# A fused convolution and expert layer: the first batch normalised by load groups, centring from the batch boundary on, 64x64 transposes, and squares of x1 on GpSimd

### What is the reference?

```python
x = x + conv_ref(_ln_c(x), ...)     # xc = (x - mean_c) * rstd_c;  xn = group_norm(xc, 8 groups)
                                    # xc + w2 @ relu(w1 @ xn + b1) + b2
t = _to_tokens(x)                   # (B, 16384, 64)
t = t + ffn_ref(_ln_t(t), ...)      # logits = z @ gate.T; softmax over the tokens; top 8 of each expert
                                    # pooled rows -> two layers with gelu -> scatter-add at the picked tokens
x = _from_tokens(t, x)
```

### What was edited?

- The first batch is centred by load groups: its sums go to st2, with a mean for each group, and its jobs alternate between the banks of bc and of cv. The loads of the second batch wait for one group each.
- Of later batches the first two load groups are summed in steps 5 and 7 of the iteration before last, the others in step 2; the mean is made for each half of the batch, and the C jobs start in step 0.
- The group norm of the next batch moves from the boundary into step 7; the boundary is gone, and steps run from 0 to 7.
- A unit's 8 transposes of 128x128 become 16 that read 64 partitions each, into the two banks that logits use as well (tl); one eviction of 1024 columns takes the place of two of 512. The logits wait for that eviction, and the next transposes for the eviction of the logits.
- The squares of x1 are made by GpSimd (`tensor_tensor` multiply) and not by ScalarE, between its additions, whose order a table (ADDS_AT) gives.

```diff
-L_JOBS = {(1, 1): 0, (1, 2): 1, (4, 1): 2, (4, 2): 3}
-C_JOBS = {(1, 3): 0, (2, 0): 1, (2, 1): 2, (2, 2): 3, (3, 0): 4, (3, 1): 5, (3, 2): 6, (4, 0): 7}
-S_JOBS = {(5, 1): 0, (5, 2): 1, (5, 3): 2, (6, 0): 3, (6, 1): 4, (6, 2): 5, (7, 0): 6, (7, 1): 7}
+C_JOBS = {(0, 1): 0, (0, 2): 1, (0, 3): 2, (1, 1): 3, (2, 3): 4, (3, 0): 5, (3, 1): 6, (3, 2): 7}
+S_JOBS = {(4, 2): 0, (4, 3): 1, (5, 1): 2, (5, 2): 3, (5, 3): 4, (6, 1): 5, (6, 2): 6, (6, 3): 7}
+L_JOBS = {(1, 2): 0, (1, 3): 1, (2, 0): 2, (2, 2): 3}
...
-TOP_AT = {2: 0, 3: 1, 5: 2, 6: 3}
-LATE_ADDS = (6, 7)
+TOP_AT = {2: 0, 3: 1, 4: 2, 5: 3}
+ADDS_AT = {4: (0,), 5: (1, 2), 6: (3, 4), 7: (5, 6), 0: (7,)}
...
-        pt, lgp, st1, st2 = banks("pt"), banks("lgp"), banks("st1"), banks("st2")
+        tl, st1, st2 = banks("tl", 2), banks("st1"), banks("st2")
+        lgp, pt = tl[:, 0:CH], tl[:, CH:2 * CH]
+        first_banks = [bc, cv]
...
-            sp.wait_ge(sumx_done, 1)
             for m in range(NG):
+                sp.wait_ge(sumx_done, m + 1)
                 load(1, m, 1)
...
-            def tokens(b, par, u, sl):
+            def tokens(b, par, u):
                 pe.wait_ge(x1_done, NU * b + u + 1)
-                wait(pe, tok_done, NCH * b + 2 * u + sl)
-                for k in range(4):
-                    mm = pe.transpose(pt[:, P * k:P * k + P], unit(xs[par], u)[:, 4 * sl + k:UN:8], ident[:])
+                wait(pe, tok_done, NU * b + u)
+                wait(pe, lcopy_done, NU * b + u)
+                for k in range(8):
+                    for h in range(HALVES):
+                        r = slice(C * h, C * h + C)
+                        mm = pe.transpose(tl[:, CH * h + C * k:CH * h + C * k + C], unit(xs[par], u)[r, k:UN:8], ident[r, r])
                 mm.then_inc(t_done, 1)

             def logits(b, par, u):
-                pe.wait_ge(x1_done, NU * b + u + 1)
-                wait(pe, lcopy_done, NU * b + u)
+                pe.wait_ge(tok_done, NU * b + u + 1)
...
+            def step(it, s):
+                par, n = it % 2, it + 1
+                conv, p1 = it < NB, n < NB
+                b, u = (it, s - 1) if s else (it - 1, NU - 1)
+                if conv:
+                    conv1(it, par, s)
+                if b >= 0:
+                    tokens(b, b % 2, u)
+                spread_at(it, (s, 0))
+                if s == NU - 1 and p1:
+                    norm_sums(n)
+
+                if s % 2 == 0 and b >= 0 and s != 2:
+                    if s == 4 and p1:
+                        xc_square_sums(n, 3)
+                    x1_sums(b, b % 2, u // 2)
+                if s == 2 and p1:
+                    x_sums(n, 2)
+                    x_sums(n, 3)
+                if s % 2 == 1 and s >= 3:
+                    x1_square_sums(it, (s - 3) // 2)
+                if s == 1 and p1:
+                    xc_square_sums(n, 0)
+                if not p1 and s in PAIR_AT:
+                    spread_pixels(PAIR_AT.index(s))
+                spread_at(it, (s, 1))
+                if conv:
+                    conv2(it, s)
+                if s == NU - 1 and p1:
+                    norm_bias(n)
+                if b >= 0:
+                    logits(b, b % 2, u)
+                spread_at(it, (s, 2))
+
+                if s == 0 and b >= 0:
+                    x1_square_sums(b, NG - 1)
+                if s == 2:
+                    x1_sums(it, par, 0)
+                if s == 1 and p1:
+                    xc_square_sums(n, 1)
+                if s == 3 and p1:
+                    xc_square_sums(n, 2)
+                if s in (5, 7) and n + 1 < NB:
+                    x_sums(n + 1, (s - 5) // 2)
+                spread_at(it, (s, 3))
+
+            def prologue():
+
+                for m in range(NG):
+                    first_x_sums(m)
+                    if m >= 1:
+                        xc_square_sums(0, m - 1)
+                    for k in (2 * m, 2 * m + 1):
+                        spread_stat(-1, "C", k)
...
+                xc_square_sums(0, NG - 1)
+                for k in range(NU):
+                    spread_stat(-1, "S", k)
+                x_sums(1, 0)
+                norm_sums(0)
+                x_sums(1, 1)
+                norm_bias(0)
...
-            def square_x1(b, par, u):
-                act.wait_ge(x1_done, NU * b + u + 1)
-                wait(act, grp_done, NG * b + u // 2)
-                nc.scalar.activation(unit(sqx, u, 2), unit(xs[par], u), ACT.Square).then_inc(sqx_done, 1)
...
+            def square_x1(b, u):
+                pool.wait_ge(x1_done, NU * b + u + 1)
+                wait(pool, grp_done, NG * b + u // 2)
+                xu = unit(xs[b % 2], u)
+                nc.gpsimd.tensor_tensor(unit(sqx, u, 2), xu, xu, ALU.mult).then_inc(sqx_done, 1)
+
+            def step(it, s):
+                b, u = (it, s - 1) if s else (it - 1, NU - 1)
+                n = it + 1 if s else it
+                if b >= 0:
+                    square_x1(b, u)
+                if 0 < n < NB:
+                    for k in ADDS_AT.get(s, ()):
+                        add(n, k)
+                if it == NB - 1 and 1 <= s <= 3:
+                    gather(2 * s - 2)
+                    gather(2 * s - 1)
```

More of the change, by code:

```diff
@@ L71, in jobs_of @@
     if tl:
-        jobs.update({at: ("L", k) for at, k in (L_JOBS if p1 else LAST_L_JOBS).items()})
-        jobs[M_JOB if p1 else LAST_M_JOB] = ("M", it - 1)
+        jobs.update({at: ("L", k) for at, k in L_JOBS.items()})
+        jobs[M_JOB] = ("M", it - 1)
     return jobs
@@ L314, in store @@
             def store(b, u):
-                sp.wait_ge(tok_done, NCH * b + 2 * u + 2)
+                sp.wait_ge(tok_done, NU * b + u + 1)
                 sp.dma_start(out_ts[b][u], tok[u % 2][:].rearrange("p h t c -> p h (t c)")).then_inc(stored[u % 2], 16)
[L318 to L330, removed]
+            def step(it, s):
+                par, (b, u) = it % 2, (it, s - 1) if s else (it - 1, NU - 1)
+                if it == NB - 1 and 2 <= s <= 5:
+                    load_weights(s - 2)
+                if b >= 0:
+                    store(b, u)
+                if s == 0 and b >= 0 and it + 1 < NB:
+                    sp.wait_ge(grp_done, NG * it)
+                    load(it + 1, NG - 1, 1 - par)
+                if it + 2 < NB and s >= 3 and s % 2 == 1:
+                    sp.wait_ge(grp_done, NG * it + (s - 3) // 2 + 1)
+                    load(it + 2, (s - 3) // 2, par)
             for it in range(NB):
-                iteration(it, it % 2)
+                for s in range(NU):
+                    step(it, s)
+            step(NB, 0)
         @block.tensor
@@ L402, in x_sums, with first_x_sums, spread_at, spread_stat @@
                 mm = sum_group(st1[:, 0:SUB], xs[n % 2], m, NU, True)
-                if m == NG - 1:
+                if m % 2 == 1:
                     mm.then_inc(sumx_done, 1)
+            def first_x_sums(m):
+                pe.wait_ge(x_in[m], 32)
+                wait(pe, mean_ready, m)
+                sum_group(st2[:, 0:SUB], xs[0], m, NU, True).then_inc(sumx_done, 1)
             def xc_square_sums(n, m):
                 pe.wait_ge(sqc_done, NU * n + 2 * m + 2)
[L408 to L415, removed]
+                sum_group(st1[:, SUB:2 * SUB], sqc, m, SQC, n == 0).then_inc(sumsq_done, 1)
+            def spread_at(it, at):
+                if at in jobs_of(it):
+                    spread_stat(it, *jobs_of(it)[at])
+            def spread_stat(it, kind, k):
+                n, t, out = it + 1, it - 1, bc
                 if kind == "L" and k == 0:
                     pe.wait_ge(rstd2_ready, t + 1)
-                if kind == "C" and k == 0:
-                    pe.wait_ge(mean_ready, n + 1)
+                if kind == "C":
+                    pe.wait_ge(mean_ready, mean_count(n, k))
                     if n == 0:
@@ L424, in spread_stat @@
                     pe.wait_ge(rstd_ready, n + 1)
-                if at == min(jobs_of(it)):
-                    wait(pe, w1n_ready, 2 * min(it + 1, NB))
-                wait(pe, bc_used, job_count(it, kind, k) - 1)
+                if kind == "M" and n < NB:
+                    pe.wait_ge(w1n_ready, 2 * (n + 1))
+                if it >= 0 and (kind, k) == jobs_of(it)[min(jobs_of(it))]:
+                    pe.wait_ge(w1n_ready, 2 * min(it + 1, NB))
+                if it < 0:
+                    out = first_banks[k % 2]
+                    wait(pe, bc_used, job_count(it, kind, k) - 2)
+                else:
+                    wait(pe, bc_used, job_count(it, kind, k) - 1)
                 if kind == "M":
@@ L477, in iteration @@
[L477 to L508, removed]
@@ new lines, in norm_sums, with norm_bias @@
+            def norm_sums(n):
+                pe.wait_ge(gnred_ready, 2 * (n + 1))
+                if n == 0:
+                    pe.wait_ge(const_p, 2)
+                    pe.wait_ge(w_in, 16 * 18)
```

(263 more changed lines are left out.)

105 lines of the change are left out of this document (26 added, 79 removed).

### Where does the old version spend its time?

How to read it: one execution, slowest core, us unless ns; L and a number is a source line. 1 busy time by engine, 2 the same in 40 slices (tenths; PEclk the granted TensorE clock), 3 DMA queues, 4 the chain that set the end, 5 groups by cost and what they waited for, 6 DMA issues and landing times.

```text
span 733.8 us, 14038 instructions
## 1 busy us (share of the span) xinstructions
PE 563.6 (77%) x5630; PEld 286.2 (39%) x5630; DVE 479.1 (65%) x919; ACT 426.3 (58%) x658; POOL 185.0 (25%) x110
## 2 busy tenths in 40 slices
PE   2543998989898878989898889898988846731882
PEld 0222344444444434444444434443443412320582
DVE  2345346577878787778788867877788628576220
ACT  0234477768777795779496948784868523511200
POOL 1016205120702071115204320522052620011035
PEclk9999999999999999999999999999989969955555
DMA  9840034624461445244444444343112754100000
GB/s 201 173 89 0 31 115 115 178 69 130 115 173 66 134 130 163 76 128 129 130 116 117 119 112 116 116 141 91 58 59 87 164 118 116 63 28 4 2 9 21
DMA packets 35429, 73.39 MB, mean 100 GB/s; under 512 B 12292, under 2 KB 14372, under 8 KB 31268
## 3 DMA queue, kind: packets, MB, share of 16 engines
q1 hardware_dynamic: 34340, 71.44, 35.8%
q0 software_dynamic: 1024, 1.05, 0.5%
HBM read 38.40 MB, written 34.08 MB: 99 GB/s over the span
## 4 chain that ended last, share of the span: by engine, by line
PE 51%; DVE 25%; issue 13%; ACT 5%; DMA 3%; POOL 1%; SPq 1%; DVEq 0%; ACTq 0%; another core or an unknown queue 0%; POOLq 0%
PE st L344 13%; PE cv L355 8%; DVE xs L788 8%; PE bc L445 7%; PE pt L371 7%; PE lgp L381 7%; PE cv L363 4%; DVE us L780 4%; DVE lg L776 3%; DVE cnd L853 2%; DMA xs<-in_x 2%; DVE top_i L858 2%; ACT junk L669 2%; ACT lg L674 1%; ACT sqc L662 1%
## 5 line engine op out<-in xcount | busy, mean ns | idle before, releaser
L1134 POOL TENSOR_TENSOR xs<-xs,us 128x1024 f32<-128x1024 f32 x64 | 150.3, 2370 | 424.3 <-DVE gsum L780 263.8
L788 DVE SCALAR_TENSOR_TENSOR xs<-cv,vecs,xs 128x1024 f32<-128x1024 f32 x64 | 81.9, 1280 | 57.4 <-PE cv L363 36.9
L662 ACT ACTIVATE sqc<-us 128x1024 f32<-128x1024 f32 x64 | 67.5, 1055 | 79.2 <-DVE us L778 73.3
L371 PEld LDWEIGHTS pt<-ident,xs 128*128 128x128 f32 x512 | 69.2, 197 | 106.9 <-issue 105.8
L778 DVE TENSOR_TENSOR us<-xs,bc 128x1024 f32<-128x1024 f32 x64 | 77.9, 1218 | 37.5 <-PE bc L445 37.3
L355 PE MATMUL cv<-us,w1n 64*64 64x512 f32 x512 | 77.0, 674 | 27.5 <-DVE xs L788 27.5
L371 PE MATMUL pt<-ident,xs 128*128 128x128 f32 x512 | 95.4, 311 | 3.0 <-ACT tok L636 1.6
L636 ACT ACTIVATE tok<-pt 128x512 f32<-128x512 f32 x128 | 75.2, 587 | 37.6 <-PE pt L371 27.2
L630 ACT ACTIVATE hid<-cv,b1n 128x1024 f32<-128x1024 f32 x64 | 70.8, 1107 | 41.1 <-PE cv L355 41.1
L780 DVE CUSTOM_DVE_ANT_0 us<-us,bc 128x1024 f32<-128x1024 f32 x64 | 77.9, 1217 | 25.6 <-PE bc L445 25.2
L669 ACT ACTIVATE junk<-us 128x1024 bf16<-128x1024 f32 x64 | 67.5, 1055 | 39.2 <-DVE gsum L780 39.1
(11 more groups left out here) (181 smaller groups left out, 601.6 us busy)
## 6 DMA issues: line engine op xcount, KB each, us to landing
xs<-in_x SPq DMA_DIRECT2D x64, 512.0 KB, 6.5
out_rows<-tok SPq DMA_DIRECT2D x64, 512.0 KB, 3.8
us<-in_e_w SPq DMA_DIRECT2D x4, 520.0 KB
xs<-in_e_w SPq DMA_DIRECT2D x8, 256.0 KB
sqc<-out_rows,idx_all POOLq DMA_INDIRECT x16, 2.4
out_rows<-sqc,idx_all POOLq DMA_INDIRECT x16, 2.1
vecs<-in_b SPq DMA_DIRECT2D x4, 0.2 KB, 13.7
gate_bias<-in_gate_b SPq DMA_DIRECT2D x4, 0.1 KB, 12.0
```

The costliest lines, as they stand in the source:

```text
L371: mm = pe.transpose(pt[:, P * k:P * k + P], unit(xs[par], u)[:, 4 * sl + k:UN:8], ident[:])
L788: nc.vector.scalar_tensor_tensor(out=xu, in0=cv[:], scalar=vecs[:, 3:4], in1=xu, op0=ALU.add, op1=ALU.add).then_inc(x1_done, 1)
L1134: nc.gpsimd.tensor_tensor(xu, xu, su, ALU.add).then_inc(s_done, 1)
```

### How long did it take before?

| | before |
|---|---|
| time, median of 3 runs | 738.76 us (733.88 to 740.01) |
| the profiled execution | 735.55 us, span 733.8 us |
| TensorE busy | 563.6 us (77%) |
| VectorE busy | 479.1 us (65%) |
| ScalarE busy | 426.3 us (58%) |
| GpSimd busy | 185.0 us (25%) |
| chain that ended last | TensorE 51%, VectorE 25%, issue 13%, ScalarE 5%, DMA 3% |

### What happened to the run time?

Change in run time: +5.3%.

The changed kernel took 775.59 us (median of 10 runs, 772.22 to 781.90), beside 735.75 us (732.92 to 740.59) for the kernel before: a ratio of 1.053, with an interval of 1.049 to 1.057. It is slower by 40 us, where 688 us was forecast. The profiled execution took 774.04 us, with a span of 772.3 us.

A forecast was written before the change was run, and what follows sets the result against it. TensorE was taken to bound the steady part. From 738.8 us, 20 for the prologue and 35 for seven batches came off, giving 684, raised to 688 us for new waiting; range 664 to 714.

The forecast's parts named there:

- new waiting: Anywhere in the changed kernel: an allowance that raised the forecast from the summed 684 us to 688 us.
- GpSimd's squares: In each step: they add 2.37 us, 7.1 us with two additions, just under a step, so should stay off the path.
- Normalisation inside step 7: Steady part: running beside convolutions, with ScalarE relieved of the squares, it gives back 2 us of idle time per batch.
- The transposes: Steady part: sixteen on alternating row halves overlap, 1.1 us a unit against 1.48 us, saving 3 us per batch.
- the strongest way to a slower kernel: Sixteen transposes do not overlap: 1.5 us more a unit, 95 us over 64 units, about 780 us; slower overall 0.06.
- The prologue: Before the steady part: centring behind the load 12.7 us, closer scalings 5.7 us, shorter waits at sums; 20 us in all.
- The 5 us per batch: Steady part: 3 us from transposes and 2 us of idle time in each batch, 35 us over seven batches.

### Why was the prediction wrong?

The main cause of the 40 us is where GpSimd's work stands in time. VectorE's element-by-element operations on two inputs from SBUF, however small, waited until the running GpSimd instruction had ended: 2.26 us for a one-column operation that takes 0.16 us otherwise. The change put a square and two additions of GpSimd beside the group norm's chain of such operations. VectorE was busy 62 to 63 us in a batch, and 57 us once GpSimd was kept idle there; TensorE waited for the chain, up to 6.6 us, or for what comes behind it. With GpSimd idle beside the group norm and beside the merge of the top values, and all its work kept, the kernel took 734.9 us and not 775.6. The second cause is the table of scaling jobs: the first one stands directly behind the chain that makes rstd, and TensorE waited for it in each batch. With the scaling jobs from the next step on as well, and the additions behind them, the kernel took 706.8 us. So the change cost 69 us in two places and gained 29 us elsewhere; the forecast had allowed 4 us for new waiting.

- **GpSimd's squares, at 2.37 us in each step and 7.1 us with two additions, were to stay off the path.** This step failed. It asked only whether GpSimd finishes in time, and it does: a square took 1.89 us, 6.6 us with two additions, and the trace shows no wait of TensorE for a square. What it does to VectorE meanwhile was left out. The Trainium skill says it, on the page "SBUF — State Buffer", section "SBUF: two separate sides": the port pair that VectorE and GpSimd share is an exclusive lock, taken for a whole instruction by a VectorE operation with two SBUF inputs or in a two-port mode, or by a GpSimd operation, and the loser fully blocks. The trace agrees: 2.26 us and not 0.16, each ending with a GpSimd instruction. It also fits that the large operations with one input in PSUM did not grow (the scaling took 1,218 ns on average beside 1,217 ns before), and that a reduction with one input, between two blocked ones, took 0.17 us.
- **The old kernel's hold on two additions was overlooked.** It kept GpSimd idle during the group norm, and the change drops it. In the old kernel, dropping that hold alone cost 18 us (754.1 us in a single run, beside 736.3 us), although there the additions hit little more than one operation in a batch.
- **Normalisation inside step 7, beside convolutions, was to give back 2 us per batch.** The reverse: the last six operations of the group norm's chain, 1.2 us in the old kernel, took 7.0 us in some batches and 5.0 us in the others. TensorE's wait for it was 20.1 us in total, beside 2.4 us; nearly all of that are three waits of over 6 us. A further cost is the clock. Behind a wait of 6.17 us the next group of 16 logit matmuls took 1.93 us and not 1.07, at a granted clock of 0.50, its lower level, 1.2 GHz; over a whole batch the mean was 0.89 or 0.94, and 0.95 or 1.00 in the old kernel.
- **The place of the first scaling job was not looked at.** rstd comes from five VectorE operations behind x1 of step 4, and the job that needs it moved from step 5 to the middle of step 4. TensorE waited 21.1 us for it in total, 17.8 us more than in the old kernel. Starting the scaling jobs one step later, with the additions behind them, gave 28.3 us in one pair of kernels and 28.2 us in another. That is 10 us above the wait itself. The slower clock behind the wait is of that size, about 1.8 us in one batch: after a wait of 2.56 us, 8 convolution matmuls took 1.99 us and not 1.09, and 16 sums 1.93 us and not 1.07, at a granted clock near 0.50.
- **The transposes were right.** Forecast 1.1 us a unit, measured 1.11 us, beside 1.48 us before: sixteen small transposes on alternating row halves do overlap (286 ns each, but 69 ns of busy time), and the strongest way to a slower kernel that was named, 780 us without that overlap, came near the measured time by luck. Its own terms, 738.8 less 20 for the prologue and 95 more for the transposes, add up to 814 us.
- **The prologue was right in kind, not in size.** Forecast 20 us less; the first x1 comes 12.3 us earlier (66.3 beside 78.6 us), because the first batch's group norm ran beside GpSimd's additions as well. With those additions held back it came 18.2 us earlier (60.4 us).
- **The 5 us per batch did not come, even without both waits.** A batch then took 70.8 us on average over five batches, beside 70.3 us before. In one batch the trace shows 3.4 us less for transposes (12.2 to 8.8 us), and 2.6 us more of waiting at the spread matmuls, whose one pair of banks is still filled and read in turn. That these banks are the reason is read from the trace and was not tested. The gain of the kernel without the two waits over the old one, 29.8 us in the span, lies in the prologue (18.2 us), in the tail behind the last x1 (2.3 us) and, for the rest, in the last batch, which took 59.3 us from its first unit of x1 to its last and not 69.2 us.

The sum for the change: from the first x1 to the last 53 us more (610.4 beside 557.2 us), 12.3 us less ahead of it and 2.4 us less behind it, 38.5 us in the span.

What stays open: with the squares put back on ScalarE and all else as changed, the kernel still took 771.0 us, in a single run. That shows that the squares on GpSimd are not what costs the time by themselves, but how that run's loss divides among the additions, the early scaling job and ScalarE's load was not separated.

### What carries over to other kernels?

Before work moves to GpSimd, or its work moves in time, list which VectorE operations with two SBUF inputs will run beside it; a chain of tiny ones on the critical path can lose one whole GpSimd instruction for each. A wait in the old code that seems to guard no data may be there to keep an engine quiet, so ask what it kept apart before dropping it. When an experiment removes one stall and the time does not move, look whether the same work now stalls the next chain before giving up the theory.

### What did the runs show of the hardware that was not expected?

- VectorE's blocked operations came in only where one GpSimd instruction ended: each of two successive 128x1 operations lost nearly one full addition (2.26 us each). So did a 128x128 `tensor_scalar` with one tensor from SBUF (w1n, 2.46 us where it met an addition, 0.28 us with GpSimd idle).
- Not every VectorE operation waits: while GpSimd was adding or squaring, a search for the places of top values in 1024 columns took 1.22 us and a `tensor_scalar` on one column 0.15 us, as with GpSimd idle.
- A GpSimd multiply that reads one 128x1024 tensor as both inputs took 1.89 us, and an addition of two such tensors 2.37 us.
